# A new order for the four engines' work in a chunked delta-rule attention

**Trace summary.** One profiled execution on the slowest core, in us unless ns is written; L12 is line 12 of the kernel. 1 busy time (PEld: TensorE's weight loads), 2 busy tenths in 40 slices (PEclk: granted clock), 3 DMA queues, 4 the chain that ended last, 5 costly groups with the idle time before them and its releaser, 6 DMA issues.

```text
span 784.5 us, 21069 instructions; the slowest of 8 cores (770.6 to 784.5 us)
## 1 busy us (share of the span) xinstructions
PE 666.6 (85%) x8716; PEld 558.2 (71%) x8716; DVE 563.0 (72%) x1228; ACT 448.5 (57%) x972; POOL 412.6 (53%) x680
## 2 busy tenths in 40 slices
PE   8787866568898899889898988998798889898987
PEld 7476754356787688678777866786687678788876
DVE  4226689869998998899889979989946658501432
ACT  2125565567767876786677568768723661322232
POOL 0620207686788588568838875887788150000000
PEclk9899968589999999899999999999958878657999
DMA  8402003003001300210040022001100120000000
GB/s 241 169 1 74 1 21 117 1 1 136 2 2 45 107 2 3 89 63 1 2 150 3 2 76 76 2 2 25 54 1 2 30 95 1 1 2 1 2 1 14
DMA packets 9344, 31.67 MB, mean 40 GB/s; under 512 B 800, under 2 KB 3616, under 8 KB 9120
## 3 DMA queue, kind: packets, MB, share of 16 engines
q1 hardware_dynamic: 9248, 30.32, 12.0%
HBM read 30.05 MB, written 0.26 MB: 39 GB/s over the span
## 4 chain that ended last, share of the span: by engine, by line
PE 46%; DVE 27%; ACT 12%; issue 7%; POOL 6%; DMA 2%; SPq 1%; DVEq 0%; ACTq 0%
PE bank L738 39%; DVE acc L2046 10%; DVE X L2043 6%; PE bank L616 3%; ACT acc L1467 3%; POOL LT L2810 2%; PE bank L207 2%; ACT Ztf L1467 2%; POOL LZ L2813 2%; DVE C L2095 2%; DMA wsb<-in_wsd 2%; DVE sp_t L2046 1%; DVE Rs L2046 1%; DVE Pd L2161 1%; ACT L1468 1%
## 5 line engine op out<-in xcount | busy, mean ns | idle before, releaser
L2046 DVE SCALAR_TENSOR_TENSOR acc<-bank,vc,acc 128x255 f32<-128x255 f32 (+2 forms) x432 | 178.2, 472 | 39.1 <-ACT acc L1467 38.7
L2043 DVE TENSOR_TENSOR X<-KQ,Fl 128x640 f32<-128x640 f32 x128 | 121.1, 968 | 1.1 <-ACT Fl L1468 1.1
L2810 POOL TENSOR_TENSOR LT<-LA,LZ 128x120 f32<-128x120 f32 (+26 forms) x217 | 102.8, 474 | 15.9
L738 PE MATMUL bank<-X 128*32 128x20 f32 (+3 forms) x4096 | 85.6, 214 | 29.6 <-DVE X L2043 13.0
L2813 POOL TENSOR_TENSOR LZ<-LZ,LT 128x120 f32<-128x120 f32 (+26 forms) x217 | 101.4, 467 | 17.0
L1467 ACT ACTIVATE Us<-bank 128x128 f32<-128x128 f32 x128 | 35.5, 278 | 124.5 <-PE bank L738 123.1
L738 PEld LDWEIGHTS bank<-X 128*32 128x32 f32 x4096 | 70.5, 119 | 47.7 <-issue 16.1
L738 PE MATMUL bank<-xT,WK 128*128 128x256 f32 x320 | 89.1, 429 | 10.0 <-DVE acc L2046 9.2
L2783 POOL COPY X<-KQ 128x640 f32<-128x640 f32 x32 | 28.9, 905 | 121.6 <-PE bank L738 70.1
L738 PEld LDWEIGHTS bank<-xT,WK 128*128 128x128 f32 x320 | 65.5, 215 | 26.5 <-DVE acc L2046 15.2
L1467 ACT ACTIVATE acc<-bank,vc 128x256 f32<-128x256 f32 x144 | 60.1, 471 | 42.3 <-PE bank L738 42.1
(11 more groups left out here) (187 smaller groups left out, 1422.0 us busy)
## 6 DMA issues: line engine op xcount, KB each, us to landing
WK<-in_wkq SPq DMA_DIRECT2D x8, 1408.0 KB, 8.0
WV<-in_wv SPq DMA_DIRECT2D x8, 1152.0 KB, 5.7
wu<-in_wu SPq DMA_DIRECT2D x8, 512.0 KB, 8.4
WO<-in_wo SPq DMA_DIRECT2D x8, 256.0 KB, 3.8
wdh<-in_wd SPq DMA_DIRECT2D x1, 1024.0 KB, 13.0
cs<-in_cst SPq DMA_DIRECT2D x1, 472.0 KB, 14.7
wl<-in_wlow SPq DMA_DIRECT2D x1, 320.0 KB, 13.2
vc<-in_vec SPq DMA_DIRECT2D x1, 312.5 KB, 18.7
```

The lines of the kernel that those rows point to most:

```text
L738: return e.matmul(o, l, r, start=start, stop=stop, skip_group_check=True)
L2043: return e.tensor_tensor(o, a, b, op)
L2046: return e.scalar_tensor_tensor(out=o, in0=a, scalar=sc, in1=b, op0=op0, op1=op1)
L2810: e.tensor_tensor(tmp, LA[:, j + 1:32, 8 * (j % R) + j // R].unsqueeze(2).broadcast_to([P, rr, cc]), LZ[:, j, 0:cc].unsqueeze(1).broadcast ...
```

**Timings so far.**

| | us |
|---|---|
| time, median of 3 runs (lowest to highest) | 784.44 (780.34 to 788.02) |
| span of the profiled execution, slowest core | 784.5 |
| spans of the eight cores | 770.6 to 784.5 |
| TensorE matmuls busy | 666.6 (85%) |
| VectorE busy | 563.0 (72%) |
| ScalarE busy | 448.5 (57%) |
| GpSimd busy | 412.6 (53%) |

**Task.**

```python
x = x + 0.5 * ffn(layernorm(x))
x = x + attn(layernorm(x))
x = x + 0.5 * ffn(layernorm(x))

# attn
q = l2norm(short_conv(h @ Wq.T)); k = l2norm(short_conv(h @ Wk.T)); v = short_conv(h @ Wv.T)
log_alpha = -exp(A_log) * softplus(h @ Wf1.T @ Wf2.T + dt_bias)
beta = sigmoid(h @ Wb.T)
# per chunk, per head; G is the running sum of log_alpha
M    = tril(sum_d k_t * exp(G_t - G_s) * (beta * k)_s, -1)
rhs  = v - (k * exp(G)) @ S
u    = solve_triangular(M, rhs, unit_diagonal=True)
o    = scale * ((q * exp(G)) @ S + attn(q, k, G) @ u)
S    = exp(G_last) * S + (beta * k * exp(G_last - G)).T @ u
out  = (o * rstd(o) * onorm_w * sigmoid(gate)) @ Wo.T

# ffn: Hadamard transform, gate and up products, silu(gate) * up, Hadamard transform, down product
```

**Modification.** All four lists of steps are permuted, ahead of the loop, in it and behind it; the two tables of buffer hand-over follow. The steps themselves, their sizes and the semaphores that they wait on stay. Two further things differ in the lists: the number of `warm` calls (39 ahead of the loop become 123, 86 behind it become 30), and ScalarE's loads of the Silu table, which are now written out ahead of the Silu steps. The diff is cut to examples of each part.

```diff
 # TensorE, ahead of the loop
             project_k(0, 4)
+            warm(7)
+            warm(7)
             decay(0)
             warm(7)
+            warm(7)
...
             project_v(0, 0)
-            warm(7)
+            project_v(0, 1)
...
             project_v(0, 2)
+            project_v(0, 3)
+            warm(7)
+            warm(7)
             products(0, 2, 0)
             products(0, 2, 1)
-            project_v(0, 3)
 # TensorE, in the loop
             for p in range(2, NS):
                 rhs(p - 3, 0, 3)
-                products(p - 1, 0, 1)
+                update(p - 3, 1, 2)
                 solve(p - 3, 0, 3)
-                update(p - 3, 1, 2)
                 turn(p - 2, 3)
                 update(p - 3, 0, 3)
+                project_k(p, 2)
                 rhs(p - 3, 1, 3)
-                project_k(p, 2)
                 rhs(p - 3, 0, 4)
+                products(p - 1, 0, 1)
 # TensorE, behind the loop
             solve(last - 1, 1, 2)
-            warm(2)
-            rhs(last - 1, 0, 3)
-            warm(2)
             solve(last - 1, 0, 3)
-            warm(2)
             update(last - 1, 1, 2)
-            warm(2)
-            turn(last, 3)
-            warm(2)
             update(last - 1, 0, 3)
...
+            output(last, 1)
             net.down(0, 2)
             net.down(0, 3)
-            output(last, 1)
             net.down(0, 4)
             net.down(0, 5)
+            net.turn(1)
 # ScalarE, in the loop
+                length(p - 2, 1)
+                factors(p - 1, 3)
                 turned(p - 2, 2)
                 solve(p - 3, 1, 2)
-                factors(p - 1, 3)
                 solve(p - 3, 0, 3)
+                e.preload_act_table(ACT.Silu)
                 silu_k(p, 0)
                 silu_k(p, 1)
                 tap_k(p, 2)
                 solve(p - 3, 1, 3)
+                solve(p - 3, 0, 4)
                 turned(p - 2, 3)
-                solve(p - 3, 0, 4)
-                length(p - 2, 1)
+                e.preload_act_table_set("natural_log_exp_and_others")
                 factors(p - 1, 4)
+                factors(p - 1, 5)
 # ScalarE, behind the loop
             net.gate(0, 5)
+            out_square(last, 1)
+            e.preload_act_table_set("natural_log_exp_and_others")
+            out_root(last, 0, 1)
+            out_root(last, 1, 1)
+            e.preload_act_table(ACT.Silu)
             net.gate(0, 6)
             net.gate(0, 7)
             e.preload_act_table_set("natural_log_exp_and_others")
-            out_root(last, 0, 1)
-            out_root(last, 1, 1)
 # VectorE, in the loop
                 rhs(p - 3, 0, 3)
                 conv_k(p, 1, 0)
+                lengths(p - 2)
                 levels(p - 1, 0, 2)
+                levels(p - 1, 0, 3)
                 update(p - 3, 1, 2)
                 update(p - 3, 0, 3)
                 distance(p - 1, 4)
-                levels(p - 1, 0, 3)
-                diagonal(p - 2)
                 rhs(p - 3, 1, 3)
                 rhs(p - 3, 0, 4)
 # GpSimd, in the loop
                 rows(p - 2, 28)
+                spread(p - 1, 0, 1)
                 level(p - 1, 2)
                 level(p - 1, 3)
+                spread(p - 1, 1, 1)
                 spread(p - 1, 0, 0)
                 spread(p - 1, 1, 0)
-                spread(p - 1, 0, 1)
-                spread(p - 1, 1, 1)
                 spread(p - 1, 2, 1)
+                spread(p - 1, 3, 1)
                 spread(p - 1, 2, 0)
-                spread(p - 1, 3, 1)
```

More of the change, by code:

```diff
@@ L982, in delta_tensor @@
             warm(7)
+            warm(7)
+            warm(7)
+            warm(7)
             project_k(0, 4)
+            warm(7)
+            warm(7)
             decay(0)
             warm(7)
+            warm(7)
+            warm(7)
+            warm(7)
+            warm(7)
+            warm(7)
+            warm(7)
+            warm(7)
+            warm(7)
             project_v(0, 0)
+            project_v(0, 1)
             warm(7)
-            beta()
-            total(0)
-            project_v(0, 1)
+            warm(7)
@@ new lines, in delta_tensor @@
+            warm(7)
+            warm(7)
+            warm(7)
+            warm(7)
+            warm(7)
+            warm(7)
+            warm(7)
+            warm(7)
+            warm(7)
+            warm(7)
+            warm(7)
+            warm(7)
+            total(0)
+            warm(7)
+            project_k(1, 0)
+            project_k(1, 1)
+            warm(7)
+            warm(7)
+            warm(7)
+            warm(7)
+            warm(7)
+            warm(7)
+            warm(7)
@@ new lines, in delta_tensor @@
+            products(0, 0, 0)
+            decay(1)
+            beta()
+            project_k(1, 2)
+            products(0, 0, 1)
+            warm(7)
+            warm(7)
+            products(0, 0, 2)
+            warm(7)
+            products(0, 0, 3)
+            warm(7)
+            products(0, 0, 4)
+            warm(7)
+            warm(7)
+            warm(7)
+            warm(7)
+            warm(7)
+            warm(7)
+            warm(7)
+            warm(7)
+            warm(7)
+            warm(7)
@@ new lines, in delta_tensor @@
+            warm(7)
+            project_k(1, 3)
+            warm(7)
+            warm(7)
+            warm(7)
+            warm(7)
+            warm(7)
+            warm(7)
+            project_k(1, 4)
+            products(0, 1, 0)
+            products(0, 1, 1)
+            products(0, 1, 2)
+            products(0, 1, 3)
+            products(0, 1, 4)
+            gate(0)
+            warm(7)
+            warm(7)
+            warm(7)
+            warm(7)
+            project_v(0, 2)
+            project_v(0, 3)
@@ new lines, in delta_tensor @@
+            warm(7)
+            warm(7)
+            products(0, 2, 0)
+            products(0, 2, 1)
+            products(0, 2, 2)
+            products(0, 2, 3)
+            products(0, 2, 4)
+            warm(7)
+            warm(7)
+            warm(7)
+            warm(7)
+            warm(7)
+            warm(7)
+            warm(7)
+            warm(7)
+            total(1)
+            warm(7)
+            warm(7)
+            warm(7)
+            warm(7)
+            warm(7)
+            warm(7)
@@ new lines, in delta_tensor @@
+            warm(7)
+            warm(7)
+            warm(7)
+            warm(7)
+            warm(7)
+            warm(7)
+            products(0, 3, 0)
+            products(0, 3, 1)
+            products(0, 3, 2)
+            turn(0, 0)
+            products(0, 3, 3)
+            products(0, 3, 4)
+            warm(7)
+            warm(7)
+            warm(7)
+            warm(7)
+            warm(7)
+            turn(0, 1)
+            warm(7)
+            warm(7)
+            warm(7)
+            warm(7)
@@ L991, in delta_tensor @@
+            warm(7)
+            warm(7)
+            project_k(2, 0)
+            turn(0, 2)
             warm(7)
@@ L1109, in delta_tensor @@
                 project_v(p - 1, 2)
+                project_v(p - 1, 3)
                 products(p - 1, 2, 0)
                 products(p - 1, 2, 1)
-                project_v(p - 1, 3)
+                products(p - 1, 2, 2)
                 first(p - 2, 0)
-                products(p - 1, 2, 2)
                 second(p - 2, 0)
@@ L1144, in delta_tensor @@
                 rhs(p - 2, 1, 1)
-                turn(p - 1, 2)
+                products(p, 0, 0)
+                rhs(p - 2, 0, 2)
                 solve(p - 2, 1, 1)
-                rhs(p - 2, 0, 2)
                 update(p - 2, 1, 1)
                 solve(p - 2, 0, 2)
+                turn(p - 1, 2)
                 rhs(p - 2, 1, 2)
                 update(p - 2, 0, 2)
-                products(p, 0, 0)
                 solve(p - 2, 1, 2)
@@ L1156, in delta_tensor @@
             rhs(last - 2, 0, 3)
-            products(last, 0, 1)
+            update(last - 2, 1, 2)
             solve(last - 2, 0, 3)
-            update(last - 2, 1, 2)
-            turn(last - 1, 3)
             update(last - 2, 0, 3)
@@ L1163, in delta_tensor @@
             rhs(last - 2, 0, 4)
+            products(last, 0, 1)
             solve(last - 2, 1, 3)
+            turn(last - 1, 3)
             solve(last - 2, 0, 4)
@@ L1168, in delta_tensor @@
             rhs(last - 2, 1, 4)
-            project_v(last, 0)
-            products(last, 0, 2)
+            rhs(last - 2, 0, 5)
             solve(last - 2, 1, 4)
-            rhs(last - 2, 0, 5)
             update(last - 2, 1, 4)
             solve(last - 2, 0, 5)
-            products(last, 0, 3)
[L1176 to L1180, removed]
+            project_v(last, 0)
+            rhs(last - 2, 1, 5)
+            products(last, 0, 2)
+            solve(last - 2, 1, 5)
+            update(last - 2, 0, 5)
+            update(last - 2, 1, 5)
+            project_v(last, 1)
+            rhs(last - 2, 0, 6)
+            rhs(last - 2, 1, 6)
```

(159 more changed lines are left out.)

711 lines of the change are left out of this document (277 added, 434 removed), and 7 rows, old and new, of the table last.

**Outcome.** Change in run time: -5.4%.

The changed kernel takes 740.52 us (median of 4 runs, 736.87 to 746.65) against 786.23 us for the kernel before (median of 4 runs, 780.34 to 789.04). The ratio is 0.946, 95% interval 0.938 to 0.954, or about 43 us less. The span of the profiled execution is 742.1 us on the slowest core; the eight cores take 728.3 to 742.1 us.

A forecast was written before the change was run, and what follows sets the result against it. The prediction took VectorE to set the loop's pace, TensorE to be full behind it and no engine ahead of it; 784.4 - 11 behind - 6 in the loop + 4 ahead gave about 771 us, range 754 to 791.

The forecast's parts named there:

- Behind the loop, forecast minus 11 us: Behind the loop: 56 dropped extra-matmul calls free 25.7 us of TensorE work, less than half of it as time, minus 11 us.
- call this stretch full: Behind the loop: TensorE is full, working 60.02 of 67.00 us and then 72.25 of 84.00 us.
- Ahead of the loop, forecast plus 4 us: Ahead of the loop: 84 added calls, 39 us, just fit 42.5 us of idle TensorE but delay products, plus 4 us.
- no engine is full: Ahead of the loop: of 146.00 us TensorE works 103.53 and VectorE 112.18, at a mean clock of 0.84.
- In the loop, forecast minus 6 us: In the loop: a new order shortens some VectorE waits and opens others, 1 us a pass in six passes, minus 6 us.
- The waits that the prediction named: In the loop: VectorE's two large waits, 12.5 and 11.7 us in five passes, 4.8 us a pass, the most to regain.
- the forecast microsecond or two: In the loop: the gain expected from the new order, put at 1 us a pass.
- The way to slower: Behind the loop: clock falls from 0.90 to 0.66, the drop costs about 10 us, 798 us total; slower by over 1%: 0.19.

**Why the prediction was wrong.**

The change makes the kernel faster by about 43 us (ratio 0.946; medians 786.2 and 740.5 us), and the main cause is the part behind the loop: with the new steps there alone, and all else as before, the kernel took 765.7 us instead of 789.5, ratio 0.968, about 25 us. The part ahead of the loop alone gave ratio 0.982, about 14 us. The direction, faster, was forecast, and the size was missed: 771 us with a range down to 754.

- **Behind the loop, forecast minus 11 us: the term was mis-sized.** The prediction counted only the 56 extra matmuls that go, and gave the order of the useful steps no value. It measured minus 25 us. The old order with 30 extra matmuls in place of 86 came to ratio 0.986, 11 us, which is the forecast number; the new order with the same 30 gave 0.968, 14 us more. Part of the 14 lies at the end. The order moves the last root of the attention ahead of the last two gate steps, so that from the first to the second half of the layernorm behind it it is 17.7 us (707.06 to 724.76) instead of 24.3 us (742.60 to 766.87). That is nearly all of the 7 us that the last stage gained, at the price of two more table loads of 1.28 us each; it came with 62 extra matmuls as with 30, but the move was not varied by itself. The other part lies in the last two recurrences, 84.1 us in the old order and 72.6 us in the new with the same 30 extra matmuls. There TensorE is idle for some 3 instead of 10 us (one core of each), as one head's matmuls run while the other head's result is on VectorE and ScalarE, and it runs at a mean clock of 0.80 instead of 0.72. The new order with 62 extra matmuls took 88.1 us there, no less than the old order with 86, and TensorE was busy for 81.6 of them. So the prediction was right to call this stretch full, and wrong to stop there: 39.4 of TensorE's 132 us of busy time were extra matmuls, and once most of them are gone the order decides how much of the rest is waiting.
- **Ahead of the loop, forecast plus 4 us: the wrong side.** The prediction saw 84 more extra matmuls against 42.5 us of idle TensorE and asked only what they delay. The new steps there gave minus 14 us on their own. It also priced the 84 at 39 us with the 0.46 us of a stretch at clocks of 0.66 and 0.90; at the 1.00 of the changed kernel one took 0.25 us, all 123 of them 31.3 us. The main reason is the order of the steps: VectorE's convolutions had waited 15.2 us for ScalarE's first taps, and wait 2.7 us now. The longest of these waits, 5.1 us, stood behind table loads and other steps on ScalarE; behind others ScalarE itself waited for TensorE. The prediction had this stretch as "no engine is full" and did not look for what VectorE, busy for 112 of 146 us, waited for. With 39 extra matmuls in the new order the kernel took 778 and 781 us, with 123 it took 777 us, so the extra ones are no large cost; already with 39 the second running sum of the decays, the landmark ahead of the loop, began 6 us earlier than in the old order, of the 9 us that it gained with 123. Whether they help is not settled: 17 of the 39 stood in one row and held up ScalarE for 5.3 us, so number and place were varied together.
- **In the loop, forecast minus 6 us: not found.** With the old loop put back into the changed kernel the ratio was 0.948 against 0.946, and the passes took 420.5 against 425.1 us in the median. The waits that the prediction named did shrink, from 12.5 to 7.0 and from 11.7 to 7.9 us in five passes, and VectorE's work did too, from about 64.8 to 62.2 us a pass. At a clock of 1.00 a new pass is even the forecast microsecond or two shorter, 67.6 to 69.4 us against 69.4 to 71.6. But waits for TensorE of 15.2 and 11.0 us came in, for the norm's product and for the pair products, and 34 of 48 passes had a granted clock of 0.94 or less, before 8 of 48; at 0.90 a pass takes 74.5 us. The limit moved from VectorE to TensorE, whose share of the chain rose from 46% to 68%. Why the clock is lower in the new loop was not varied. The traces have the new loop some 2 to 5 us longer, but no run compares the two loops on one chip.
- **The way to slower, a lower clock behind the loop once the extra matmuls go, did not come in the changed kernel, and did in the old order.** Over the last two recurrences the mean clock is 0.85 before and 0.83 after, in the last one 0.90 and 1.00. With 30 extra matmuls in the old order it fell from 0.85 to 0.72, and TensorE's busy time there fell by 3 us only, from 76.8 to 73.9. So the 11 us of that kernel agree with the forecast 11 in part by luck: the prediction took the clock as unchanged, and it was not.

What is not settled: the new order with all 86 extra matmuls was not run, only with 62. And the ends measured apart multiply to a ratio of 0.951, while the whole came to 0.946; the stretch ahead of the loop ran at a clock of 1.00 there and at 0.81 in the runs of the ends, which fits the difference but was not varied by itself.

**What to carry to other kernels.**

A stretch that is busy with filler is full only for that filler: take its busy time off first, and read what is left for waits, where the order decides. Then look at the granted clock of every version, since taking filler out of an order with gaps can lower it and give the time back (here the old order had 0.85 with the filler and 0.72 without, and the new order 0.80 with as little). Two independent recurrences belong side by side step by step. Where no engine is full, look up what the busiest one waits for, and what stands ahead of that step in the releasing engine's own list. A gain on an engine whose work lies within a few microseconds of the next engine's is easily given back: here VectorE at 64.8 and TensorE at 65.9 us a pass.

**What the runs showed of the hardware.**

- A VectorE product of 128x640 floats takes 0.78 us at the least and 1.38 us at the most. Four of them took 2.99 us while GpSimd was idle and 4.68 us while GpSimd was busy for 4.59 of the 4.68 us. The kernels have the same 128 of these products, and with another overlap of the two engines they sum to 108.1 instead of 121.1 us; GpSimd's `kexp` products fell from a mean of 1036 to 834 ns. By the Trainium skill, page "SBUF — State Buffer", section "SBUF: two separate sides", a VectorE operation with two SBUF inputs and a GpSimd operation that reads SBUF take turns at a shared port pair, each for a whole instruction. The trace agrees that they slow each other, with the numbers above; whether one of them stands still for a whole instruction is not to be seen in it. The four of each case in order of time, VectorE in the kernel before at 119.66 us and in the changed one at 241.62 us:

```profile
119.66 4.68 DVE L2043 TENSOR_TENSOR X<-KQ,Fl 128x640 f32<-128x640 f32 x4
```

```profile
241.62 2.99 DVE L2093 TENSOR_TENSOR X<-KQ,Fl 128x640 f32<-128x640 f32 x4
```

- With 123 extra matmuls the granted clock ahead of the loop, from 60 to 130 us, was 0.81 on all eight cores in the experiments, and 1.00 on all eight in the run of the result. The Trainium skill, page "TensorE: Matmul & The Clock Gate", section "Seeing it yourself", tells of a current limiter that takes a whole die to 13/16 of the clock. 13/16 is 0.8125, and the traces of the experiments agree with its size; in the run of the result, with the same matmuls on all cores, it did not set in there.
- A table load of ScalarE holds it for 1.28 us and no more: the next activation starts 0.02 us behind it (a load at 69.05, the activation at 70.35 us in the changed kernel). The Trainium skill, page "ScalarE: Activation LUTs", section "What ACT_TABLE_LOAD costs", gives 1283 ns for the load, which the trace shows as well, and adds a drain of about 1380 ns, which is not seen here.
